# Graph network on one core: gathers spaced by rests on GpSimd, a layer's first far sums moved back, and a PSUM copy of layer 0 on ScalarE

**Profiler page.** One profiled execution on the slowest core, in us unless ns is written; L12 is line 12 of the kernel. 1 busy time (PEld: TensorE's weight loads), 2 busy tenths in 40 slices (PEclk: granted clock), 3 DMA queues, 4 the chain that ended last, 5 costly groups with the idle time before them and its releaser, 6 DMA issues.

```text
span 3572.9 us, 62503 instructions
## 1 busy us (share of the span) xinstructions
PE 2991.6 (84%) x22952; PEld 1746.4 (49%) x22952; DVE 1462.3 (41%) x3427; ACT 1246.2 (35%) x2139; POOL 2034.4 (57%) x2568
## 2 busy tenths in 40 slices
PE   0079999999999999995689899999868888987888
PEld 0035555555555555553345555555434544554445
DVE  5478888888888888861000000001001101011001
ACT  1078888888888888860000000000000000000000
POOL 3718778887778888782554545454344344344342
PEclk9989999999999999998789999999889998998899
DMA  2243444534445354458477777777657767776772
GB/s 53 42 110 104 137 129 114 149 103 141 122 121 146 95 152 117 128 147 193 114 170 177 173 172 179 190 171 188 166 128 166 170 160 171 175 172 154 161 172 54
DMA packets 338275, 508.15 MB, mean 142 GB/s; under 512 B 253775, under 2 KB 289750, under 8 KB 309850
## 3 DMA queue, kind: packets, MB, share of 16 engines
q1 hardware_dynamic: 183583, 289.68, 31.9%
q10 hardware_dynamic: 111192, 151.49, 15.9%
q0 software_dynamic: 43200, 62.97, 8.7%
HBM read 352.40 MB, written 151.51 MB: 141 GB/s over the span
## 4 chain that ended last, share of the span: by engine, by line
PE 57%; POOL 16%; issue 12%; DMA 8%; DVE 4%; ACT 1%; another core or an unknown queue 1%; SPq 0%; POOLq 0%; DVEq 0%; ACTq 0%
PE ps L1087 29%; PE ps L1097 16%; DMA dst_stage<-in_dst 7%; POOL far_rows L674 5%; PE ps L1068 4%; PE ps L1150 2%; POOL attr_stage L696 2%; POOL attr_parts L701 2%; POOL blocks L661 2%; PE ps L1151 2%; ACT blocks L773 1%; POOL attr_parts L694 1%; POOL node_rows L711 1%; PE ps L1121 1%; DVE blocks L842 1%
## 5 line engine op out<-in xcount | busy, mean ns | idle before, releaser
L674 POOL DMA_INDIRECT far_rows<-parts,far_src x1200 | 1244.8, 1037 | 1120.1 <-DMA far_src<-in_src 397.9
L1087 PE MATMUL ps<-blocks,parts 125*128 125x400 fp8e4 x7500 | 1718.5, 344 | 31.7 <-issue 26.9
L773 ACT ACTIVATE blocks<-ps 125x505 fp8e4<-125x505 f32 x2000 | 1162.6, 734 | 221.9 <-PE ps L1068 187.1
L1087 PEld LDWEIGHTS ps<-blocks,parts 125*128 125x128 bf16 x7500 | 760.8, 103 | 521.3 <-issue 112.5
L1097 PE MATMUL ps<-blocks,parts 125*64 125x400 fp8e4 x7500 | 789.0, 343 | 118.9 <-issue 118.8
L1068 PE MATMUL ps<-is_key,is_low 128*125 128x505 bf16 x2000 | 772.5, 393 | 80.9 <-DVE is_key L904 69.9
L968 DVE COPY z<-ps 125x256 f32<-125x256 f32 x75 | 31.9, 425 | 1652.4 <-remote 1091.2
L904 DVE TENSOR_SCALAR is_key<-from_one,parts 128x500 bf16<-128x500 f16 x2000 | 686.0, 392 | 32.5 <-PE ps L1068 28.7
L1097 PEld LDWEIGHTS ps<-blocks,parts 125*64 125x64 bf16 x7500 | 400.5, 111 | 484.9 <-issue 330.1
L1068 PEld LDWEIGHTS ps<-is_key,is_low 128*125 128x125 bf16 x2000 | 276.0, 139 | 343.6 <-DVE is_key L904 152.2
L797 ACT COPY acc_sb<-ps 128x500 f32<-128x500 f32 x50 | 28.8, 575 | 1076.4 <-PE ps L1125 732.2
(11 more groups left out here) (100 smaller groups left out, 1390.9 us busy)
## 6 DMA issues: line engine op xcount, KB each, us to landing
blocks<-counts SPq DMA_DIRECT2D x100, 1137.5 KB
counts<-blocks ACTq DMA_DIRECT2D x25, 4375.0 KB
blocks<-counts SPq DMA_DIRECT2D x100, 1050.0 KB
far_rows<-parts,far_src POOLq DMA_INDIRECT x1200
attr_stage<-in_edge_attr SPq DMA_DIRECT2D x250, 64.0 KB
blocks<-counts SPq DMA_DIRECT2D x100, 132.0 KB
counts<-blocks ACTq DMA_DIRECT2D x25, 507.8 KB
blocks<-counts SPq DMA_DIRECT2D x100, 121.9 KB
```

The costliest lines, as they stand in the source:

```text
L674: nc.gpsimd.indirect_dma_start(far_rows[:, g % 2, h, j, :], None, parts_d[layer], bass.IndirectOffsetOnAxis(ap=far_src[:, g % 2, h, j:j + ...
L773: nc.scalar.activation(blocks[0:L, b % 2, :, n * W:(n + 1) * W], build[0:L, c % BUILD, 0:COLS].rearrange("p (t w) -> p t w", w=W), ACT.Cop ...
L1087: wide = nc.tensor.matmul(acc_ps(g), parts[0:L, layer % 2, t, 0:2, :].rearrange("p k d -> p (k d)"), blocks[0:L, g % 2, t, :], start=(t == ...
```

**Starting point.**

| | before |
|---|---|
| median of three runs | 3581.91 us (3572.14 to 3589.49) |
| profiled execution | 3574.67 us, its span 3572.9 us |
| TensorE busy | 2991.6 us (84%) |
| VectorE busy | 1462.3 us (41%) |
| ScalarE busy | 1246.2 us (35%) |
| GpSimd busy | 2034.4 us (57%) |
| mean granted TensorE clock | 0.934 |
| gathers | 1200, mean 1037 ns on GpSimd |

**Task.**

```python
def conv(h, W, b):
    m = jnp.concatenate([h[dst], h[src], edge_attr], axis=1) @ W + b
    return jax.ops.segment_sum(m, dst, num_segments=n_nodes)
h = jax.nn.relu(conv(x, W1, b1))
h = jax.nn.relu(conv(h, W2, b2))
x = _layernorm(x + conv(h, W3, b3))
```

**Patch.** The pace by TensorE's progress goes. In layers 1 and 2 GpSimd issues the 16 gathers of a batch without waiting for TensorE, and rests before the 1st, the 6th and the 11th: a rest is two dependent elementwise instructions on a buffer that is not otherwise in use. The lists of indices are held four batches deep instead of two, and loaded one batch earlier. One semaphore a buffer counts a batch's gathers, instead of one for each far group. The far sums of a layer's first batch are moved behind the second quarter of the batch after it; those of all other batches stay at the batch's end, now behind the second half of the convolution. In layer 0 the copy of the sums out of their bank moves from VectorE to ScalarE, where it stands ahead of the evictions of the next block.

```diff
-    PACE = 12
+    LISTED = 4
+    PAUSES = [0, 5, 10]
...
         def load_far(engine, g):
-            s = g % 2
-            if g >= 2:
-                for h in range(FAR):
-                    engine.wait_ge(far_landed[s][h], g // 2 * J * DMA)
-            if g >= BATCHES + 2:
-                engine.wait_ge(masked, far_group(g - 2, FAR - 1) + 1)
+            s = g % LISTED
+            before = g - LISTED
+            if before >= 0:
+                engine.wait_ge(far_landed[before % 2], (before // 2 + 1) * FAR * J * DMA)
+            if before >= BATCHES:
+                engine.wait_ge(masked, far_group(before, FAR - 1) + 1)
...
+            rests = [0]
+
+            def rest():
+                for k in range(2):
+                    nc.gpsimd.tensor_scalar(attr_stage[:, 2:4, :], attr_stage[:, 0:2, :], 1.0, None, ALU.mult
+                                            ).then_inc(rested, 1)
+                    rests[0] += 1
+                    pool.wait_ge(rested, rests[0])
 
             def gather_batch(g):
-                for h in range(FAR):
-                    for j in range(J):
-                        i = (h * J + j) // 2
-                        if g % BATCHES and j % 2 == 0:
-
-                            pool.wait_ge(paced, (g - 1 - BATCHES) * FAR * J // 2 + i + 1)
-                        gather_rows(g, h, j)
+                for i in range(FAR * J):
+                    if i in PAUSES:
+                        rest()
+                    gather_rows(g, i // J, i % J)
...
+            def keep_acc(g):
+                act.wait_ge(far_summed, (g + 1) * FAR)
+                if g:
+                    act.wait_ge(conv_ready, g)
+                nc.scalar.copy(acc_sb, acc_ps(g, slice(0, B))).then_inc(acc_kept, 1)
+
             for b in range(BATCHES):
+                if b >= 2:
+                    keep_acc(b - 2)
                 for n in range(BUILDS):
                     keep_counts(b, n)
                 store_counts(b)
+            for g in (BATCHES - 2, BATCHES - 1):
+                keep_acc(g)
 
             load_attr(act, BATCHES + 1)
             load_far(act, BATCHES + 1)
+            load_far(act, BATCHES + 2)
...
-                if g + 2 < ALL:
-                    load_far(act, g + 2)
+                keep_acc(g)
+                if g + 3 < ALL:
+                    load_far(act, g + 3)
...
                     if g >= 1:
-                        if n == 1:
-                            keep_acc(g - 1)
-                        elif n == 6:
+                        if n == 6:
                             keep_attr(g - 1)
...
-                wide = nc.tensor.matmul(acc_ps(g), parts[0:L, layer % 2, t, 0:2, :].rearrange("p k d -> p (k d)"),
-                                        blocks[0:L, g % 2, t, :], start=(t == 0), stop=False)
-                if layer and t % PACE == 0 and t // PACE < FAR * J // 2:
-                    wide.then_inc(paced, 1)
+                nc.tensor.matmul(acc_ps(g), parts[0:L, layer % 2, t, 0:2, :].rearrange("p k d -> p (k d)"),
+                                 blocks[0:L, g % 2, t, :], start=(t == 0), stop=False)
...
                     last = apply_narrow(g, tiles)
                     last.then_inc(block_used[q], 1)
-                    if q == 3:
-                        for h in range(FAR):
-                            sum_far(g, h)
                     if g % BATCHES == 0:
                         if q == 0:
                             conv(g - 1, range(T))
+                    elif g % BATCHES == 1:
+                        if q == 0:
+                            turn_h(g - 1)
+                        elif q == 1:
+                            for h in range(FAR):
+                                sum_far(g - 1, h)
+                        elif q == 2:
+                            conv(g - 1, [0, 1])
                     elif q == 0:
                         turn_h(g - 1)
                     elif q == 1:
                         conv(g - 1, [0, 1])
                     elif q == 2:
                         conv(g - 1, [2, 3])
+                if g % BATCHES == 1:
+                    conv(g - 1, [2, 3])
+                if g % BATCHES:
+                    for h in range(FAR):
+                        sum_far(g, h)
```

More of the change, by code:

```diff
@@ L117, in gnn_kernel @@
         far_masks = sb("far_masks", [P, 2, FAR, J, GW], bf16)
-        far_src = sb("far_src", [P, 2, FAR, J], i32)
-        far_dst = sb("far_dst", [P, 2, FAR, J], i32)
+        far_src = sb("far_src", [P, LISTED, FAR, J], i32)
+        far_dst = sb("far_dst", [P, LISTED, FAR, J], i32)
         w_src = [sb(f"w_src{n}", [2 * D, D]) for n in range(LAYERS)]
@@ L214, in gnn_kernel @@
         w_loaded = sem("w_loaded")
-        far_src_loaded = [sem(f"far_src_loaded{k}") for k in range(2)]
-        far_dst_loaded = [sem(f"far_dst_loaded{k}") for k in range(2)]
-        far_landed = [[sem(f"far_landed{k}_{h}") for h in range(FAR)] for k in range(2)]
+        far_src_loaded = [sem(f"far_src_loaded{k}") for k in range(LISTED)]
+        far_dst_loaded = [sem(f"far_dst_loaded{k}") for k in range(LISTED)]
+        far_landed = [sem(f"far_landed{k}") for k in range(2)]
         parts_stored = [sem(f"parts_stored{n}") for n in range(LAYERS)]
@@ L226, in gnn_kernel @@
         far_summed = sem("far_summed")
-        paced = sem("paced")
+        rested = sem("rested")
         attr_kept = sem("attr_kept")
@@ L667, in gather_rows @@
                 if h == 0 and j == 0:
-                    pool.wait_ge(far_src_loaded[g % 2], (g // 2 + 1) * FAR * DMA)
+                    pool.wait_ge(far_src_loaded[g % LISTED], (g // LISTED + 1) * FAR * DMA)
                     if g % BATCHES <= 1:
@@ L675, in gather_rows @@
                     far_rows[:, g % 2, h, j, :], None, parts_d[layer],
-                    bass.IndirectOffsetOnAxis(ap=far_src[:, g % 2, h, j:j + 1], axis=0)).then_inc(far_landed[g % 2][h], DMA)
-            def gather_batch(g):
-                for h in range(FAR):
-                    for j in range(J):
-                        i = (h * J + j) // 2
-                        if g % BATCHES and j % 2 == 0:
-                            pool.wait_ge(paced, (g - 1 - BATCHES) * FAR * J // 2 + i + 1)
-                        gather_rows(g, h, j)
+                    bass.IndirectOffsetOnAxis(ap=far_src[:, g % LISTED, h, j:j + 1], axis=0)).then_inc(far_landed[g % 2], DMA)
+            rests = [0]
[5 more added lines that the diff above has]
+                    pool.wait_ge(rested, rests[0])
+            def gather_batch(g):
+                for i in range(FAR * J):
+                    if i in PAUSES:
+                        rest()
+                    gather_rows(g, i // J, i % J)
             def split_attr(n):
@@ L793, in _ @@
             for g in range(BATCHES, ALL):
-                act.wait_ge(far_summed, (g + 1) * FAR)
-                act.wait_ge(conv_ready, g)
-                nc.scalar.copy(acc_sb, acc_ps(g, slice(0, B))).then_inc(acc_kept, 1)
-                if g + 2 < ALL:
-                    load_far(act, g + 2)
+                keep_acc(g)
+                if g + 3 < ALL:
+                    load_far(act, g + 3)
                 act.wait_ge(turned, g + 1)
@@ L926, in make_far_masks @@
             def make_far_masks(g):
-                dve.wait_ge(far_dst_loaded[g % 2], loads_of(g) * FAR * DMA)
+                dve.wait_ge(far_dst_loaded[g % LISTED], ((g - BATCHES) // LISTED + 1) * FAR * DMA)
                 for h in range(FAR):
@@ L932, in make_far_masks @@
                         out=far_masks[:, g % 2, h, :, :],
-                        in0=far_dst[:, g % 2, h, :].rearrange("p (j a) -> p j a", a=1).to_broadcast([P, J, GW]),
+                        in0=far_dst[:, g % LISTED, h, :].rearrange("p (j a) -> p j a", a=1).to_broadcast([P, J, GW]),
                         scalar=float((g % BATCHES * PER_BATCH + PER_BATCH - FAR + h) * GW - 1),
@@ L936, in make_far_masks @@
                         op0=ALU.subtract, op1=ALU.is_equal).then_inc(masked, 1)
[L938 to L942, removed]
             def keep_attr(b):
@@ L1025, in _ @@
                         nc.vector.tensor_copy(deg[:, :], deg_ps).then_inc(deg_kept, 1)
-            keep_acc(BATCHES - 1)
             keep_attr(BATCHES - 1)
@@ L1118, in sum_far @@
                 pe.wait_ge(masked, far_group(g, h) + 1)
-                pe.wait_ge(far_landed[g % 2][h], (g // 2 + 1) * J * DMA)
+                pe.wait_ge(far_landed[g % 2], (g // 2 + 1) * FAR * J * DMA)
                 for j in range(J):
```

**Forecast.** TensorE was taken to bound all three layers, 84% busy, the rest waits and a clock below full. Terms of 65, 20, 50 and 25 us sum to 160: 3582 - 160 = 3422, say 3425 us, between 3330 and 3550 us.

**Outcome.** New time over old: 0.9172, so faster.

The changed kernel takes 3286.48 us (median of 10 runs, 3265.14 to 3301.12) against 3575.87 us for the kernel before on the same chip: a ratio of 0.9172, 95% interval 0.9144 to 0.9200, so 8.3% less. The profiled execution took 3274.82 us, span 3273.0 us.

A forecast was written before the change was run, and what follows sets the result against it.

The forecast's parts named there:

- the clock: TensorE in layers 1 and 2: its clock falls less often, 20 us.
- the two layer starts: Starts of layers 1 and 2: gather wait shrinks about 15 us, 32 us stretch nearly goes, gaps go; 50 us together.
- the first two terms: TensorE: 65 us from gaps away from the layer starts, 20 us from a clock that falls less often.
- the other two: 50 us at the starts of layers 1 and 2, and 25 us from shorter waits for keys in layer 0.
- the gaps' term: TensorE away from the layer starts: some 40% of its unexplained gaps go, 65 us.
- The figure of 40%: Share of TensorE's unexplained gaps away from the layer starts expected to go, 65 us.
- the depth of the lists: Lists are there earlier, so a batch's 16 gathers fit into about 26 of its 36 us; no separate gain given.
- Layer 0: VectorE no longer waits for the sums; TensorE's 69.9 us of key waits shrink about 1 us a batch, 25 us.
- The rival: Gathers burst beside block loads, rests too short: 48 batches lose 3 us more each, about 3650 us; slower 0.08.

**Why the prediction was wrong: right mechanism, terms too small, and one part not weighed.**

**The main cause.** The kernel became 8.3% faster because TensorE no longer stalls beside long rows of indirect gathers, and so also stays longer at its full clock. Taking the rests out of the changed kernel gave 3851.21 us, against 3286.48 us with them and 3562.36 us for the kernel before. Making the rests 0.54 us long instead of 1.81 us gave 3638.7 us. So without rests of that length nothing of the gain is left. The rests give their full gain only with the second part, the lists of indices, four batches deep and loaded a batch earlier: with lists of two the changed kernel took 3441.49 us, and rests alone in the kernel before gave 3430.69 us. Of the some 290 us, then, rests alone give about 130 us, and the early lists some 155 us on top of them.

**Where the sum was off.** The prediction added up 160 us: 65 for gaps of TensorE away from the layer starts, 20 for the clock, 50 for the two layer starts, 25 for layer 0. Between the profiled executions 300 us went: 287 in the steady batches of layers 1 and 2 (all but the first two of each), 3 at the two layer starts and 14 in layer 0, less 4 ahead of it. So the first two terms, 85 us together, stand against 287, and the other two, 75 us, against 17; the second error hid some of the first.

**The step that failed: the size of the gaps' term.** The prediction read TensorE's unexplained gaps in layers 1 and 2, some 240 us, as an effect of gathers issued back to back, and that was right. It then let only 40% of those away from the layer starts go, 65 us. They were 193 us (40% of that is 77), and 11 us are left after the change: 94% went. The trace of before had the answer. Call it a row when gathers follow one another with under 0.9 us between them: 237.0 of 237.9 us lie behind the 7th or a later gather of a row, and the changed kernel has no row over six. The figure of 40% rested on no row of the trace.

**The term that went with it: the clock.** The prediction gave 20 us for a clock that falls less often. In the steady batches TensorE had spent 280 us at 1.2 GHz, 190 us of it busy, and spends 43 us there after, 33 us of it busy. At that level half of the busy time is lost, so the clock alone is worth an estimated (190 - 33) / 2 = 78 us. The mean clock of 0.90 had been quoted, but not turned into a price. After a stretch of gaps the granted clock is down, and 26 wide matmuls take 6.77 us instead of 4.56. The Trainium skill, page "TensorE: Matmul & The Clock Gate", section "HAM oscillation — how this bites in real kernels", describes a loop whose waits make TensorE start its next work at the lower rate, and prices the throttled time at one half; the trace agrees, as behind the gaps the wide matmuls first start 0.33 us apart, and at full clock 0.17 us apart. TensorE's busy time in the steady batches fell by 132 us in all. What the clock leaves of it was not taken apart; a narrow matmul that stands alone between two gaps is recorded with 0.33 us, where 24 in a row take 2.22 us.

**Not weighed: the depth of the lists.** The prediction mentions that the lists are there earlier, and gives them no time. With lists two deep the gathers start some 10 us late in each batch, the node rows of the batch (its results, scaled by GpSimd in layer 1 only) come late behind them, and ScalarE copies own_sb, the features of the batch's own nodes, late. TensorE waits 113 us in all for it, nearly all in layer 1; a batch there takes 36.5 us against 30.0. The late list is in the trace of before too, where GpSimd stood up to 11.1 us for one, but there TensorE waited only 0.7 us for own_sb. That the gaps hid this wait is a reading of the traces; the runs show that it comes up when the gaps go.

**The layer starts: 3 us instead of 50.** The prediction gave 50 us for both, by moving a layer's first far sums half a batch back and by the end of gaps. The start of layer 2 did get shorter, from 98 to 77 us, but it was 77 us also with rests alone, and 80 us with the move undone: the rests did it. The start of layer 1 got longer, from 130 to 149 us; with the move undone it took 138 us. The gathers of that layer's first batch began at 1700.8 us, although layer 0 ended 10 us earlier than before, when they began at 1696.5 us: the last stores of layer 0, which they wait for, took ScalarE's queue 18.2 us to issue instead of 2.2. TensorE's half batch was done long before the gathers landed, and it then waited 53 us, where the prediction had the 41 us of before shrink by 15. Undoing the move changed the whole time by nothing that can be measured (3282.24 us). That the block loads asked for by the half batch hold up these stores was not tried.

**Layer 0: right in kind, too large.** The copy of the sums on ScalarE halved TensorE's wait for keys (VectorE's compares), from 69.9 to 35.6 us, but the wait for GpSimd's splits of the edge attributes rose from 9.5 to 36.6 us. The layer was 14 us shorter, not 25. It was not run by itself; over the traces of all kernels the 24 batches took 1313 to 1331 us with the copy on ScalarE and 1330 to 1337 us with it on VectorE, so its size is some 10 us and only roughly known.

**The rival.** The way to the other side was that the rests are too short and each batch loses more, 3650 us. With rests of 0.54 us the kernel took 3638.7 us. At 1.81 us they were long enough.

**The pace** by TensorE's progress, which the change takes out, is worth little once there are rests: putting it back gave 3296.08 us.

**What stays open** is why TensorE stops beside such rows. The start of layer 2 in the kernel before shows it bare, with TensorE doing one matmul every 0.7 to 2.8 us and the DMA engines busy only 0.20 of the time, so it was not the load on them:

```profile
2647.25 0.94 POOL L674 DMA_INDIRECT far_rows<-parts,far_src  x1 [0.30 <-issue]
2647.40 0.20 PE L1121 MATMUL ps<-far_masks,far_rows 128*128 128x50 bf16 x1 [2.60 <-issue]
...
2650.20 0.20 PE L1121 MATMUL ps<-far_masks,far_rows 128*128 128x50 bf16 x1 [2.60 <-issue]
```

The Trainium skill, page "Runtime: NRT & Kernel Launch", section "Instruction fetch mechanics", says that TensorE's instructions come by DMA in blocks of 16 KiB ahead of their use. The traces have 101 transfers of 16384 bytes in layers 1 and 2, before as after, with medians of 1.3 and 1.4 us. None is in flight in that stretch, and in the whole of the two layers only during 6 of the 238 us of gaps; a late fetch is not shown. Nor is it a backlog of the gathers' data: from 2627 us on the last data packet of each gather ended 2.0 to 2.3 us after its issue, while the gaps of 2.6 us went on. After the change three gathers or more were on their way for 552 us, with 6 us of gaps, and before for only 314 us. Whether gathers spaced evenly, 1.6 us apart as they are on average with rests, would do as well as rows with breaks was not tried.

**What to carry to other kernels.**

If an engine that should be bound by its own work shows small waits that end on nothing, lay them against what another engine was issuing at the time, by place in its row: here the place in a row of gathers explained 237 of 238 us, and a rest of 1.8 us in every five or six gathers was worth some 130 us by itself. Price a gap on TensorE with the matmuls behind it, which start at half clock, and not by its own length alone; count for this only the time at the lower level in which it is busy. When a large stall goes, look for the next wait in the ring that it had hidden: here it was a load of 8 KB of indices that had to be issued a batch earlier.

**What the runs showed of the hardware.**

- Indirect gathers of 128 rows issued every 1.25 us by GpSimd hold up the issue of matmuls from the 7th or 8th gather of a row on, mostly from the 9th or 10th, though the profile shows nothing that TensorE waits for and the DMA engines are busy only 0.20 of the time where the gaps are longest. The matmuls between the gaps start in steps of about 0.7 us or a multiple of it.
- The length of the break decides: 3.1 us from one gather's start to the next, every five or six, leaves 11 us of gaps (38 and 44 us where the lists come late); 1.8 us at the same places leaves 215 us.
- The same 16 gathers a batch cost 42.5 us a batch in one row, 35.9 to 37.7 us in rows that TensorE's progress broke up (one of mostly 9 to 13 a batch, and short ones), and 30.0 to 31.2 us in rows of five and six with rests; the median batch is then 29.6 us in layer 1 and 29.8 us in layer 2.
